# A transformer layer on 8 cores: activation straight from PSUM, expert halves, and attention parts on other engines

### What does this kernel compute?

```python
x = x + attention(layernorm(x), wq, wk, wv, wo)   # x: (8, 512, 128); 16 heads of 8, 4 key heads, RoPE, causal
x = x + experts(layernorm(x), ...)                # 16 experts, 4 chosen per token, width 128

logits = x @ router_w + router_b
topv, topi = jax.lax.top_k(logits, K)
topw = jax.nn.softmax(topv, axis=-1)
gu = jnp.einsum('th,ehf->tef', x, gate_up_proj) + gate_up_bias
gate = jnp.minimum(gu[..., ::2], LIMIT)           # LIMIT 7.0, ALPHA 1.702
up = jnp.clip(gu[..., 1::2], -LIMIT, LIMIT)
glu = gate * jax.nn.sigmoid(gate * ALPHA)
act = (up + 1.0) * glu
expert_out = jnp.einsum('tei,eih->teh', act, down_proj) + down_bias
out = jnp.einsum('te,teh->th', scores, expert_out)
```

### What does the change do?

The gate's clip moves behind the activation: ScalarE applies the sigmoid-gelu to the product in PSUM, and VectorE takes the minimum with its value at the limit. GpSimd's clip of up also subtracts LIMIT + 1. Eight experts run in two halves of 256 tokens, the rest whole, with eight buffers for the activations. The last two routes' exponentials and the parts of the maxima are computed on GpSimd. The last tile's causal mask is added by TensorE ahead of the scores. Stacking and maxima matmuls use row groups of 32 and of 64, in turn. The scale of the weights comes from the largest entry of their Gram matrix (32 bf16 matmuls) rather than from absolute sums. The RoPE constants arrive in two transfers.

```diff
+CONST = {"cos_k": P, "sin_k": P, "cos_B": S // 2, "sin_B": S // 2, "ones_rows": 1}
+CONST_A = {"cos_A": S // 2, "sin_A": S // 2}
...
-E.5.0.0 E.5.0.1 E.6.0.0 mT.7 E.6.0.1 onT.1 oc.2 x2.0 E.7.0.0 E.7.0.1 onT.2 x2.1 oc.3 RU.0.0 RG.0.0 lexp.0 RU.1.0 x2.2 onT.3
-RG.1.0 RG.2.0 RU.2.0 RG.3.0 RU.3.0 RU.0.1 RG.0.1 RG.1.1 RU.1.1 RG.2.1 lexp.1 x2.3 RU.2.1 lexp.2 RG.3.1 RU.3.1 RG.0.2 RU.0.2
-RG.1.2 RU.1.2 lexp.3 RG.2.2 RU.2.2 RG.3.2 RU.3.2 rT.0 rT.1 GL.0 rT.2 rT.3 GL.1 RG.4 GL.2 RU.4 GL.3 RU.5 GL.4 RG.5 RG.6 RU.6 GL.5
...
+E.6.0.0 E.6.0.1 mT.7 oc.2 x2.0 E.7.0.0 x2.1 E.7.0.1 onT.2 oc.3 RU.0.0 GL.0.0 onT.3 RU.1.0 GL.1.0 RU.2.0 GL.2.0 x2.2 lexp.0
+lexp.1 GL.3.0 x2.3 RU.3.0 RU.4.0 GL.4.0 rT.0 rT.1 RU.5.0 GL.5.0 GL.6.0 GL.7.0 RU.6.0 GL.0.1 RU.7.0 RU.0.1 GL.1.1 RU.1.1 RU.2.1
+GL.2.1 GL.3.1 GL.4.1 rT.2 rT.3 GL.5.1 RU.3.1 RU.4.1 RU.5.1 GL.6.1 RU.6.1 RU.7.1 GL.7.1 GL.8 RU.8 GL.9 GL.10 RU.9 RU.10 RU.11
...
+M.7.0 lo.2 lo.3 M.7.1 on.0 on.1 x1.0 x1.1 x2n.0 x2n.1 on.2 lo.4 lo.5 lo.6 x1.2 on.3 lg.0 x2n.2 AC.0.0 x1.3 cs.0 lg.1 lg.2 x2n.3
+AC.1.0 cs.1 rt.0 rt.1 AC.2.0 x2l.3 cs.2 lg.3 rt.2 bi.0 bi.1 AD.0.0 AC.3.0 AD.1.0 AC.4.0 AD.2.0 AD.3.0 cs.3 AC.5.0 rt.3 AD.4.0
+AC.6.0 AC.7.0 AD.5.0 AC.0.1 AD.6.0 AC.1.1 AD.7.0 bi.2 AC.2.1 AC.3.1 bi.3 AD.0.1 AC.4.1 AD.1.1 AC.5.1 AC.6.1 AD.2.1 AD.3.1 AC.7.1
...
+pw.B pw.A late ones cut.0 cut.1 sel.0.0.0 sel.0.0.1 cut.2 sel.0.1.0 sel.0.1.1 root cut.3 hi.0 hi.1 sel.1.0.0 cut.4 hi.2 hi.3 bl
+cut.5 sel.1.0.1 sel.1.1.0 sel.1.1.1 cut.6 sel.2.0.0 hi.4 sel.2.0.1 cut.7 sel.2.1.0 sel.2.1.1 hi.5 rs.0 rs.1 x2l.0 hi.6 x2l.1
+hi.7 MN.0.0 pad rs.2 MN.1.0 MN.2.0 rs.3 x2l.2 lexp.2 MN.3.0 MN.4.0 MN.5.0 lexp.3 MN.6.0 MN.7.0 MN.0.1 MN.1.1 MN.2.1 MN.3.1
+MN.4.1 MN.5.1 MN.6.1 MN.7.1 MN.8 MN.9 MN.10 MN.11 MN.12 MN.13 MN.14 MN.15
...
+def gate_bank(n, e, part):
+    return (e - SPLIT) % 2 if part is None else n % 4
+
+
+def up_bank(n, e, part):
+    return 2 + (e - SPLIT) % 2 if part is None else n % 4
+
+
+def down_place(n, e, part):
+
+    return DOWN_EARLY[n % 2] if part == 0 else DOWN_ALL[n % 4]
...
+DOWN_EARLY, DOWN_ALL = (0, 2), (0, 2, 1, 3)
...
+        def gate_place(e, part):
+            bank = ps_s[:, gate_bank(turn(e, part) - 1, e, part), :]
+            return bank if part is None else bank[:, S // 2:S]
+
+        def up_place(e, part):
+            bank = ps_s[:, up_bank(turn(e, part) - 1, e, part), :]
+            return bank if part is None else bank[:, 0:S // 2]
...
+            def late_keys():
+
+                pool.first(g.memset(mask_t[:].bitcast(F32), 0.0)).then_inc(pads, 1)
+                pool.wait_ge(pads, 3)
+                pool.first(g.affine_select(out=mask_t[:], in_=mask_t[:], compare_op=ALU.is_ge, fill=NEG, base=0,
+                                pattern=[[0, NG], [1, P]], channel_multiplier=-1)).then_inc(late_rdy, 1)
...
+            def cut_maxima(n):
+                pool.wait_ge(mx_red, BANKS_TO[n])
+                pool.first(g.tensor_copy(mcast[:, n, :, 0, :], negmax[:, n])).then_inc(mh_done, 1)
+                pool.wait_ge(mh_done, n + 1)
+                pool.first(g.tensor_tensor(mcast[:, n, :, 1, :], negmax[:, n], mcast[:, n, :, 0, :], ALU.subtract)).then_inc(ml_done, 1)
...
-            def clip(e):
-
-                pool.wait_ge(low_done, turns(e))
-                pool.first(g.tensor_scalar(low[:, e % RING], low[:, e % RING], 2 * LIMIT, None, ALU.min)).then_inc(clip_done, 1)
...
+            def exponents(t):
+                pool.wait_ge(diff_done, t + 1)
+                pool.first(g.tensor_tensor(lexp[:, t, :], euler[:].to_broadcast([P, E]), ldiff[:, t, :], ALU.pow)).then_inc(pool_lexp, 1)
+
+            def clip(e, part=None):
+
+                pool.wait_ge(low_done, turn(e, part))
+                at = low[e % RING][:, TOKENS[part]]
+                pool.first(g.tensor_scalar(at, at, 2 * LIMIT, LIMIT + 1.0, ALU.min, ALU.subtract)).then_inc(clip_done, 1)
...
-                for i in range(NT):
-                    for part in range(3):
+                for part in range(3):
+                    for i in range(NT):
                         last = pe.first(mm(ps_s[:, i, cols(kk)], sel_k[32 * i:32 * i + 32, kk, part, :], k_parts[32 * i:32 * i + 32, part, :],
                                   start=(part == 0), stop=(part == 2)))
                 last.then_inc(done[f"K.{kk}"], 1)
...
-            def stack_pair(h, p):
-                at = PAIRS.index((h, p))
+            def stack_pairs(h, k):
...
+                two = [PAIRS.index((h, p)) for p in (2 * k, 2 * k + 1)]
...
                 for part in range(3):
-                    last = pe.first(mm(pair_bank(at)[:, HALVES[h]], sel_q[:, p, part, :], q_parts[:, part, HALVES[h]], start=(part == 0), stop=(part == 2)))
-                last.then_inc(pair_rep, 1)
-
-            def maximum(n, b):
-
-                c, i, kk = BANKS.index((n, b)), tile_of(n), GROUPS[n][1]
-                half, heads, w = b % 2, HEADS_IN_BANK[i], P * (i + 1)
-                if c >= MAX_BANKS:
-                    pe.wait_ge(mx_red, c - MAX_BANKS + 1)
-                elif c == 2:
-
-                    pe.wait_ge(done["Kl.1"], 1)
-                    pe.wait_ge(done["Kh.1"], 1)
-                first_pair = PAIRS.index(("B" if i >= 2 else "A", NG * kk + heads * (b // 2)))
+                    for at in two:
+                        p = PAIRS[at][1]
+                        rows = slice(32 * (p % NG), 32 * (p % NG) + 32)
+                        last = pe.first(mm(pair_bank(at)[:, HALVES[h]], sel_q[rows, p, part, :], q_parts[rows, part, HALVES[h]],
+                                  start=(part == 0), stop=(part == 2)))
+                        if part == 2:
+                            last.then_inc(pair_rep, 1)
...
-                bank = max_bank[c % MAX_BANKS][:, 0:heads * w].rearrange("p (h k) -> p h k", h=heads)
-                pe.first(mm(bank[:, :, P * i:w], ident_bf[:], mask[:, 0:heads, :], start=True, stop=False, skip_group_check=True))
+                banks = [max_bank[c % MAX_BANKS][:, 0:heads * w].rearrange("p (h k) -> p h k", h=heads) for c in two]
+                rows = [slice(HALF * half, HALF * half + HALF) for half in (0, 1)]
+                for bank in banks:
+                    for at in rows:
+                        pe.first(mm(bank[at, :, P * i:w], ident_bf[at, at], mask[at, 0:heads, :], start=True, stop=False, skip_group_check=True))
                 for k in range(heads):
-                    last = pe.first(mm(bank[:, k, :], Qs[:, kk, heads * (b // 2) + k, cols(i)], Ks[:, half, kk, 0:w],
-                              start=False, stop=True, skip_group_check=True))
-                last.then_inc(mx_mm, 1)
+                    for half, at in enumerate(rows):
+                        last = pe.first(mm(banks[half][:, k, :], Qs[at, kk, heads * b + k, cols(i)], Ks[at, half, kk, 0:w],
+                                  start=False, stop=True, skip_group_check=True))
+                        if k == heads - 1:
+                            last.then_inc(mx_mm, 1)
...
+                masked = GROUPS[n][0] == NT - 1 and j == i
+                if masked:
+
+                    pe.wait_ge(late_rdy, 1)
+                    pe.first(mm(ps_s[:, s % SCORE_BANKS, :], ident_bf[:], mask_t[:], start=True, stop=False))
+                pe.first(mm(ps_s[:, s % SCORE_BANKS, :], Ks[:, half, kk, cols(j)], Qs[:, kk, :, cols(i)], start=not masked, stop=True)).then_inc(sc_mm, 1)
...
-                if j == i:
+                if j == i and t < NT - 1:
                     pe.wait_ge(causal, 4 * (t + 1))
...
+            def gram(c):
...
+                upper = gu_s[:].rearrange("p e w f -> p (e w f)").bitcast(BF16).rearrange("p (n two) -> p n two", two=2)[:, :, 1]
+                blocks = 2 * E // GRAM
+                for k in range(blocks * c, blocks * (c + 1)):
+                    last = pe.first(mm(x_bank[0][:, 0:P], upper[:, cols(k)], upper[:, cols(k)], start=(k == 0), stop=(k == 2 * E - 1)))
+                if c == GRAM - 1:
+                    last.then_inc(x_fill[0], 1)
...
+            def products(e, part, which, bank):
+                at = TOKENS[part]
+                for k, (w, xp) in enumerate(((gu_hi, 0), (gu_hi, 1), (gu_lo, 0))):
+                    last = pe.first(mm(bank, w[:, e, which, :], x2hl[:, xp, at], start=(k == 0), stop=(k == 2)))
+                return last
+
+            def await_bank(e, part):
+                free = PRODUCT_FREE[turn(e, part) - 1]
+                if free:
+                    pe.wait_ge(glu_done, free)
+                    pe.wait_ge(low_done, free)
...
-
-            def sum_weights(c):
-                act.wait_ge(gu_in, 16)
-
-                q = slice(4 * c, 4 * c + 4)
-                act.alone()
-                a.activation(gu_hi[:, q].rearrange("p e w f -> p (e w f)"), gu_s[:, q].rearrange("p e w f -> p (e w f)"), ACT.Abs,
-                             accum_out=w_sum[:, c:c + 1]).then_inc(sum_done, 1)
 
...
-                act.wait_ge(gate_mm, turns(e, part))
```

(37 more changed lines are left out.)

### What does the profiler show before the change?

How to read it: one execution, slowest core, us unless ns; L and a number is a source line. 1 busy time by engine, 2 the same in 40 slices (tenths; PEclk the granted TensorE clock), 3 DMA queues, 4 the chain that set the end, 5 groups by cost and what they waited for, 6 DMA issues and landing times.

```text
span 111.1 us, 2236 instructions; the slowest of 8 cores (109.8 to 111.1 us)
## 1 busy us (share of the span) xinstructions
PE 100.7 (91%) x750; PEld 63.0 (57%) x750; DVE 89.2 (80%) x262; ACT 83.7 (75%) x173; POOL 58.6 (53%) x70
## 2 busy tenths in 40 slices
PE   4957979999999999999899998889999999999840
PEld 1335747775546364535436576655886676685630
DVE  0667589999899779915977888687899998899980
ACT  4012365897799898999966599999998999998600
POOL 6960000000044529999995721099996696884600
PEclk9999589999999999999999999999999999999998
DMA  1999998500000000000000000000000000000003
GB/s 48 145 288 339 319 326 246 219 0 3 0 0 6 0 0 0 6 0 3 0 0 0 0 6 0 3 0 0 6 0 0 0 3 0 0 0 9 0 0 94
DMA packets 2604, 5.74 MB, mean 52 GB/s; under 512 B 656, under 2 KB 2080, under 8 KB 2336
## 3 DMA queue, kind: packets, MB, share of 16 engines
q1 hardware_dynamic: 2592, 5.60, 17.1%
HBM read 5.33 MB, written 0.26 MB: 50 GB/s over the span
## 4 chain that ended last, share of the span: by engine, by line
PE 54%; DVE 26%; ACT 8%; issue 6%; DMA 2%; POOL 1%; DVEq 0%; POOLq 0%; ACTq 0%
PE ps_s L617 11%; DVE negmax L922 9%; PE ps_s L545 7%; PE ps_o L559 7%; DVE acc L1014 5%; PE ps_m L670 4%; DVE acts L1002 3%; PE ps_m L519 3%; PE ps_x L670 3%; ACT glu L780 3%; PE ps_o L625 3%; ACT low L789 2%; DMA X<-x 2%; PE ps_m L517 2%; PE ps_o L670 2%
## 5 line engine op out<-in xcount | busy, mean ns | idle before, releaser
L417 POOL TENSOR_SCALAR low<-low 128x512 f32<-128x512 f32 x16 | 24.6, 1540 | 10.2 <-ACT low L789 9.4
L402 POOL TENSOR_SCALAR_AFFINE_SELECT probs<-probs 128x512 f32<-128x512 f32 x16 | 9.9, 636 | 28.4 <-ACT probs L745 28.4
L617 PE MATMUL ps_s<-x2hl,gu_hi 128*128 128x512 f16 (+2 forms) x96 | 21.0, 309 | 0.7 <-ACT low L789 0.2
L745 ACT ACTIVATE probs<-ps_s 128x512 f32<-128x512 f32 x40 | 21.0, 614 | 0.8 <-PE ps_s L545 0.5
L922 DVE TENSOR_REDUCE negmax<-ps_m 128x1 f32<-128x512 f32 (+3 forms) x30 | 18.0, 633 | 1.3 <-PE ps_m L519 1.3
L789 ACT ACTIVATE low<-ps_s,up_b,w_neg 128x512 f32<-128x512 f32 (+2 forms) x24 | 15.5, 652 | 0.7 <-PE ps_s L617 0.4
L780 ACT ACTIVATE glu<-ps_s,gate_b,w_neg 128x512 f32<-128x512 f32 (+2 forms) x24 | 15.2, 649 | 0.5 <-PE ps_s L617 0.5
L617 PE MATMUL ps_s<-x2hl,gu_lo 128*128 128x512 f16 (+2 forms) x48 | 14.5, 308 | 0.0
L1002 DVE SCALAR_TENSOR_TENSOR acts<-low,glu 128x512 f32<-128x512 f32 x16 | 12.8, 808 | 1.2 <-ACT glu L794 1.2
L392 POOL TENSOR_SCALAR gu_hi<-gu_s,w_scale 128x512 f16<-128x512 f32 x8 | 13.4, 1677 | 0.2
L545 PE MATMUL ps_s<-Qs,Ks 128*128 128x512 bf16 x40 | 13.5, 381 | 0.0
(11 more groups left out here) (170 smaller groups left out, 187.2 us busy)
## 6 DMA issues: line engine op xcount, KB each, us to landing
gu_s<-gate_up SPq DMA_DIRECT2D x1, 2048.0 KB, 14.4
dn_s<-down SPq DMA_DIRECT2D x1, 1024.0 KB, 14.9
selq_s<-sel_q SPq DMA_DIRECT2D x1, 768.0 KB, 8.3
con<-consts SPq DMA_DIRECT2D x1, 640.5 KB, 6.6
X<-x SPq DMA_DIRECT2D x2, 128.0 KB, 2.6
out<-y_out SPq DMA_DIRECT2D x4, 64.0 KB, 1.6
selk_s<-sel_k SPq DMA_DIRECT2D x1, 192.0 KB, 6.7
w_s<-w_qkv SPq DMA_DIRECT2D x1, 176.0 KB, 3.8
```

The source lines that it names most:

```text
L417: pool.first(g.tensor_scalar(low[:, e % RING], low[:, e % RING], 2 * LIMIT, None, ALU.min)).then_inc(clip_done, 1)
L617: last = pe.first(mm(bank[:, at], w[:, e, which, :], x2hl[:, xp, at], start=(k == 0), stop=(k == 2)))
L745: act.first(a.activation(probs[:, slot(t, j), kk, half, :], ps_s[:, s % SCORE_BANKS, :], ACT.Exp)).then_inc(exp_done, 1)
```

### How long did it take before?

| what | before |
|---|---|
| median of 3 runs (lowest, highest) | 112.74 us (111.83, 112.84) |
| profiled execution | 112.75 us, span of the slowest core 111.1 us |
| busy | PE 100.7, DVE 89.2, ACT 83.7, POOL 58.6 us |
| granted TensorE clock, mean of each core | 0.980 to 1.000 |
| PE L519 maxima / L517 their masks / L498 stacking | 64 / 44 / 48 matmuls |
| PE L617 gate and up / L670 down, in the chain | 0.65 us per three of 512 columns / 0.89 us per eight |
| DVE L1002 product / L1014 sum, each | 808 ns / 339 ns |
| DVE L922 maxima, 30 and 14 of them | 18.0 and 8.9 us |
| DVE L927 parts of the maxima, casts | 8 in 1.6 us |
| ACT L731 absolute sums, with the read of the accumulator | 4.2 + 0.8 us |
| POOL L417 clip, 16 of them / L407 small power, each | 24.6 us / 559 ns |
| issue to landing of the constants (640.5 KB) | 6.6 us |

### What did the forecast say?

Attention was taken as bound by TensorE, VectorE and ScalarE together, the expert loop by TensorE and VectorE. 112.7 us less 3.5 (attention), 3.0 (experts) and 0.3 (earlier constants) gave about 106 us, range 102.5 to 109.5.

### What happened to the run time?

The kernel now needs 11.7% more time.

The changed kernel took 125.53 us (median of 4 runs, 125.08 to 126.88) against 112.79 us for the kernel before: a ratio of 1.117, 95% interval 1.1064 to 1.1275. The forecast was 106.0 us. The profiled execution has a span of 124.6 us (before 111.1) and granted clocks of 0.907 to 0.943 on its eight cores, where before they were 0.980 to 1.000.

What follows compares the result with a forecast made beforehand.

Steps and rivals of the forecast that it cites:

- The expert phase, forecast to gain 3 us: Expert loop and tail: filling VectorE's 3.85 us of idle from 62 to 78 us and fewer tail waits gain 3 us.
- the steady rate stays: Expert loop: TensorE at 1.29 + 0.89 us and VectorE at 0.81 + 4 x 0.34 keep each expert at about 2.2 us.
- The estimate of 0.56 us for small operations: GpSimd's parts of the maxima in attention: small operations take about 0.56 us each, so sixteen add 9 us.
- The attention phase, forecast to gain 3.5 us: Attention: TensorE, VectorE and ScalarE each lose 4 to 5 us of work, counted as 3.5 us for fillers and chains.
- less streaming on all three engines: Attention: TensorE loses about 4 us, ScalarE 5.0 us of absolute sums, VectorE 2.5 and 1.6 us.
- The rival: GpSimd's parts of the maxima delay attention's score matmuls: about 114 us; slower by over 1% was given 0.05.
- eight waits of 1 us: Attention, in the rival: each of eight groups waits 1 us for GpSimd's parts of the maxima.
- its pass: Experts: ScalarE drops a pass of 11.3 us.
- Two further table loads: Experts: ScalarE gains about two table loads of 1.28 us, as exponentials now lie between activations.
- VectorE's parts of the maxima: Attention: VectorE loses the parts of the maxima, 2.5 us and 1.6.

### Why was the prediction wrong?

The kernel became 11.7% slower, 12.7 us, where 106 us and a gain of 6.7 us had been forecast. The main cause is GpSimd: it became the engine that sets the end of the expert phase. The second cause is TensorE's clock in attention. With the second operation of the clip left out alone the kernel took 118.96 us (6.4 us less by ratio); with the last two exponentials made a product alone, 122.31 us (3.7 us); with all 128 rows in stacking and maxima alone, 120.75 us (4.8 us); with all three, 113.03 us, 1.0046 times the kernel before. The three single effects add to 14.9 us, more than the 12.7 that they give together: with the clip relieved alone the expert phase is already within 1.5 us of the kernel before, so relieving the exponentials as well has little left to gain.

**The expert phase, forecast to gain 3 us, lost 8.3.** The step that failed is "an expert still costs TensorE 1.29 + 0.89 us and VectorE 0.81 + 4 x 0.34, about 2.2 each, so the steady rate stays". It left GpSimd out. The clip had taken 1.54 us per expert, so it had only 0.6 us of slack. With `subtract` as a second operation it took 2.30 us on average per whole expert (1.92 to 2.43) and 2 x 1.19 us per split one, above the 2.2 us of the loop. The diff line that adds the operation was there to be costed. The clips rose from 24.6 to 37.4 us, and from 89 to 113 us the chain of waits is clips alone. Without the second operation they took 28.3 to 30.5 us, and the time from the first expert product to the end was 48.2 to 49.6 us on the eight cores, where it was 48.1 to 48.3 before the change and 55.8 to 56.4 after it. The 4 to 6 us of clips that stay above the 24.6 come from the halves and from whole clips of up to 1.99 us.

**The exponentials on GpSimd were not priced.** The sum has no term for them on GpSimd, where `pow` on 16 columns took 2.97 us. The estimate of 0.56 us for small operations, read from a power of one column, did not carry over. GpSimd's long run had no gap in which to hide 5.9 us. On ScalarE the same exponential had taken 250 ns.

**The attention phase, forecast to gain 3.5 us, lost 5.2.** Two steps failed. First, that less streaming on all three engines shortens the chain. Even on a core that kept its full clock with row groups (in the kernel with a product for the power), the first expert product began at 62.66 us, against 61.7 to 63.0 us on the cores before the change and 61.9 to 63.2 us with all rows in use. From 18 to 22 us on that core VectorE was busy 3.57 of 4 us and TensorE only 2.96: the maxima on VectorE, 44 reductions with 27 us that the change left as they were, had been the chain from 17 to 26 us before, and halving TensorE's matmuls only made it wait. Second, the clock was taken as given. In the changed kernel it fell to 0.50 at 16 to 21 us and came back by about 33 us; 30 of 32 core executions had a mean clock below 0.96. With all rows in use none of 32 did. Within one execution of the kernel with a product for the power, cores of clock 0.997 and 0.919 had spans of 114.2 and 119.7 us, so there the clock alone was worth 5.5 us; putting all rows back took 4.8 us off the changed kernel.

The Trainium skill, page "TensorE: Matmul & The Clock Gate", Part 1, says that the engine's default state is throttled, at 1.2 GHz, and that activity releases the throttle, to 2.4 GHz. The trace agrees as to the two levels (1.00 and 0.50 of 2.4 GHz). With row groups TensorE was busy 2.96 to 3.28 of 4 us from 18 to 22 us on cores that kept full clock, with all rows 3.63 to 4.00. That this idle time and not the part-filled rows brings the clock down is supported but not shown: with filler matmuls of 64 rows put into the gaps, 30 of 40 core executions kept a mean clock above 0.96, and with fillers of 128 rows 23 of 32. The others lost it, in the profiled executions at about 16 us, before the first filler, and what lets it fall there stays open. Both filler kernels were slower than the changed one (129.6 and 129.8 us), since one such core in eight is enough.

**The rival was misplaced.** The strongest way to a slower kernel, priced at 114 us, named GpSimd, but for the parts of the maxima, at 0.56 us each and 9 us in all. They took 0.25 and 0.20 us, 3.6 us in all, in a stretch in which GpSimd waited 28.5 us for the maxima. The price therefore rested on the wrong work. It was also added up wrongly: eight waits of 1 us on top of 106 us are 114, and with the expert gain of 3 us lost as well, as it says, 117.

**What held.** ScalarE did lose its pass: 83.7 us of work fell to 73.0. Two further table loads came, of 1283 ns each. The Trainium skill, page "ScalarE: Activation LUTs", section "What ACT_TABLE_LOAD costs", gives about 1283 ns for the load, and the trace agrees; it adds about 1380 ns of drain to every switch. The second figure is not seen here: with all three edits the up part ended at 64.15 us, the load ran from 64.17 to 65.45 us, and the activation began at 65.47 us. VectorE's parts of the maxima moved away. And TensorE's 2.2 us per expert is the limit again once GpSimd is relieved. What the rest of the change, the relief of ScalarE with it, bought is nothing that can be measured (1.0046): from 78 to 95 us TensorE was busy 17.00 of 17 us both before the change and with all three edits, so ScalarE was not the engine that ended the phase.

### What carries over to other kernels?

Work moved to an idle engine, and a second operation added to its instruction "for free", is to be costed at that engine's own rate per step of the loop, against the step's period; here 1.54 us against 2.2 us left room for 0.6 us, and the second operation took all of it. When matmuls are made denser without the chain getting shorter, look at what TensorE's idle time does to its clock, on every core and not in one profile, since the slowest core counts. Count the reductions before halving the matmuls that feed them.

### What did the runs show of the hardware?

- GpSimd's `tensor_scalar` on f32 in place took 0.85 to 0.97 us with one operation and 1.08 to 1.22 us with two on 256 columns, and 1.53 to 1.99 against 2.09 to 2.42 us on 512 (means of four or eight). The Trainium skill, page "GPSIMD Engine Reference", section "Key points", says that GpSimd shares its SBUF interfaces with VectorE and that VectorE is structurally about twice as fast for elementwise work. No run here put the clip on VectorE, and whether VectorE's traffic makes 1.92 us of one clip and 2.42 us of another was not tried.
- GpSimd's `pow` took 0.56 us on one column, 0.73 us on two and 2.97 us on 16; `mult` on the same 16 took 0.21 to 0.43 us.
- Matmuls of 32 rows overlap whether the row groups are issued in turn or three at a time: 0.50 and 0.51 us for six of 256 columns, against 0.82 us on 128 rows (bursts with their last latency).
- With one program, TensorE's clock may fall on some cores and hold on others: mean clocks of 0.896 to 0.996 in one execution, spans of 128.1 and 119.9 us. In the kernel before, two of eight cores also fell to 0.50, at about 11 us and for about 3.4 us, and began the experts 1.1 us later than the others; three cores with the same 1.09 and 2.00 us of TensorE work in the two stretches of 2 us before 12 us kept theirs.
